# Causal attention of a one-core kernel: masking on GpSimd, values two units behind, and loads by group

## The chip, the core and the metric

The kernel runs on one core of a Trainium2 chip. The metric is the device time of one execution in microseconds. TensorE (PE) multiplies into PSUM, VectorE (DVE), ScalarE (ACT) and GpSimd (POOL) work elementwise, SyncE (SP) issues transfers. Each engine runs its own instructions in order and waits for others on semaphores.

## The reference

Two layers over x of (2, 2048, 256): a state-space layer, and an attention and expert layer. Only the attention of the second is touched:

```python
q = (x @ Wq.T).reshape(b, t, 16, 16).transpose(0, 2, 1, 3)
latent = layernorm(x @ Wdkv.T, ln_g, ln_b)
k = (latent @ Wuk.T) ...; v = (latent @ Wuv.T) ...
q = apply_rope(q); k = apply_rope(k)
scores = einsum('bhqd,bhkd->bhqk', q, k) / sqrt(16)
scores = where(causal, scores, -inf)
out = einsum('bhqk,bhkd->bhqd', softmax(scores), v)
```

with b = 2, t = 2048, 16 heads of 16 dimensions.

## The kernel before

The kernel is a row of phases. Phase `latents` computes q, k (each cut into three bf16 parts) and v by blocks of 512 tokens and stores them in DRAM (`scr["qs"]`, `scr["ks"]`, `scr["v"]`). Phase `attention` (line 1219) reads them back, phase `attention_out` multiplies by Wo.

Attention works on eight groups g (two batches by four groups of HQ = 4 heads). A group has four blocks qb of 512 queries, and block qb has 4(qb+1) key tiles kt of 128 keys: 40 units (qb, kt). The last four units of each block (kt >= 4 qb) are diagonal: units 0 to 3, 8 to 11, 20 to 23 and 36 to 39; in the d-th of them only 512 - 128 d query columns are computed.

Every score is computed twice. S1 (`scores`, line 1346) gives 128 queries by up to 512 keys, in PSUM tiles p1 (two buffers, one per head in turn); VectorE takes the maximum of each row (`largest`, line 1490). When a block is through, VectorE splits the negated maxima into three bf16 parts (`split`, lines 1498 to 1506), TensorE turns them (`maxima`, line 1358) and ScalarE copies them into rows 96 to 98 of the q tile (line 1437, four copies). S2 (line 1408) then gives 128 keys by up to 512 queries with the maximum already subtracted, in p2[0] (heads 0, 1) and p2[1] (heads 2, 3); ScalarE takes the exponential into pt (line 1469), and `values` (line 1369) multiplies by v with a column of ones, so that the sum of the weights comes along, into po. S1 runs 19 units ahead of S2 (LAG = 21 of 40), over the border of the groups. The mask of the diagonal is a matmul of an identity with a tile of -1e30: line 1349 for S1, line 1412 for S2.

After a block's last value ScalarE takes po into ob (`take`, line 1443), TensorE spreads the sum over the partitions (`sums`, line 1376, into the same PSUM tile pr as the maxima), ScalarE makes den, ln and reciprocal (lines 1449 to 1452), GpSimd divides with one Newton step (lines 1326, 1328: five operations) and issues four stores of 32 KB (line 1332).

The order on TensorE is written out by hand. In body n, heads of S1 are interleaved with S2 and the values of the unit before: s0, T0, s1, T1, s2, V(n-1), M or S, s3. Maxima stand in bodies 6, 22, 26 and 34, sums in 5, 13, 25 and behind the last body, where V(39) stands too. pt has two buffers, ob and the others one. The loops: three turns of two groups each, then two groups written out; all engines but GpSimd and SP share this form.

SP issues the loads (lines 1299 to 1304): per group 25, three of q and three of k for each head (rows repeated for the products of bf16 parts) and v in runs of 512 B. TensorE waits for all 25 of group 0 before its first S1. Before that VectorE and GpSimd clear or fill rows 96 to 127 of the eight k and eight q tiles (lines 1511, 1311).

Of the kernel before, what the change touches and what calls it, by code (L numbers as in the profile page):

```python
# [7 lines left out]
F32 = mybir.dt.float32  # L8
# [20 lines left out]
NH, HD, LAT = 16, 16, 128  # L29
VW = 32  # L30
# [1017 lines left out]
def latents(nc, alloc, w, h_t, scr):  # L1048
# [15 lines left out]
    vt = sb("la_vt", [P, SUB, NH, VW])  # L1064
# [12 lines left out]
    with nc.Block() as block:  # L1077

        @block.gpsimd
        def _(pool):  # L1080
# [3 lines left out]
            pool.memset(vt[:, :, :, HD], 1.0).then_inc(ready, 1)  # L1084
# [14 lines left out]
        def _(sp):  # L1099
# [4 lines left out]
            for b in range(B):  # L1104
                with sp.Fori(0, NB) as i:
                    n = b * NB + i
                    col = bass.ds(b * L + i * BLK, BLK)
                    for u, name in enumerate(("qs", "ks")):
                        sp.wait_ge(lo_done, n * 2 + u + 1 + LO_AHEAD)
                        for part in range(3):  # L1110
                            sp.dma_start(scr[name][part, :, col].rearrange("(k p) t -> p k t", p=P), parts[u][:, part])\
                              .then_inc(q_st[u], 16)
                        if u == 0:
                            sp.wait_ge(v_out, (n + 1) * SUB)
                            sp.dma_start(scr["v"][bass.ds(b * L + i * BLK, BLK)].rearrange("(a p) h c -> p a h c", p=P),
                                         vt[:]).then_inc(v_st, 16)
# [40 lines left out]
        def _(act):  # L1157
# [7 lines left out]
            for b in range(B):  # L1165
                with act.Fori(0, NB) as i:
# [9 lines left out]
                    for a in range(SUB):  # L1176
                        act.wait_ge(o_mm, n * SUB + a + 1)
                        act.activation(vt[:, a, :, 0:HD], po.rearrange("p (h c) -> p h c", c=HD), ACT.Copy)\
                           .then_inc(v_out, 1)
# [39 lines left out]
def attention(nc, alloc, w, scr):  # L1219
# [4 lines left out]

# [3 lines left out]
    ks = [[sb(f"at_k{p}{j}", [P, L], BF16) for j in range(HQ)] for p in range(2)]  # L1231
    qs = [[sb(f"at_q{p}{j}", [P, L], BF16) for j in range(HQ)] for p in range(2)]
# [6 lines left out]
    pt = [sb(f"at_p{u}", [P, HQ, BLK]) for u in range(2)]  # L1239
    ob, den, lnd, rec, first, error, lack = (sb(f"at_{n}", [P, BLK]) for n in "ob den lnd rec first error lack".split())  # L1240
# [6 lines left out]
     newton, on_done) = (  # L1247
        sem(f"at_{n}") for n in "consts s1 mx cut s_lo t_mm t_out s2 e pv ob b_mm den rec newton on".split())
    ones_in, zeros_in = ([sem(f"at_{n}{p}") for p in range(2)] for n in ("ones", "zeros"))
    q_in = [sem(f"at_q_in{p}") for p in range(2)]  # L1250
    on_st = [sem(f"at_on_st{u}") for u in range(2)]
# [5 lines left out]
    LAG = 21  # L1257
    LEAD = NU - LAG
    LOAD = (HQ * 6 + 1) * 16

    E_AHEAD, S1_AHEAD, PV_AHEAD, FREE = 2, 2, NU + 1, 1


    maxima_at = {(last_of[qb] + 2 + LAG) % NU: (qb, (last_of[qb] + 2 + LAG) // NU) for qb in range(QB)}
    maxima_at = {n: (qb, 1 - late) for n, (qb, late) in maxima_at.items()}
    sums_at = {last_of[qb] + 2: qb for qb in range(QB - 1)}

    def maxima_out(n, more):

        return max([QB * mg + qb + 1 for k, (qb, mg) in maxima_at.items() if k < n and (more or mg == 0)] + [1])  # L1270

    def groups(body):

        def of(eng):
            with eng.Fori(0, G // 2 - 1) as m:
                for p in range(2):
                    body(2 * m + p, p, m, True)
            for p in range(2):
                body(G - 2 + p, p, G // 2 - 1, p == 0)
        return of  # L1280

    with nc.Block() as block:

        @block.sync
        def _(sp):
            for tile, name in ((idb, "idb"), (later, "later"), (dsel, "dsel")):
                sp.dma_start(tile[:], w[name]).then_inc(consts, 16)
            for b in range(B):
                cols = slice(b * L, (b + 1) * L)
                with sp.Fori(0, NH // HQ // 2) as m:  # L1290
                    for p in range(2):
                        hq = 2 * m + p
                        g = b * (NH // HQ) + hq
                        sp.wait_ge(pv_mm, g * NU - NU + PV_AHEAD)
                        for j in range(HQ):
                            rows = bass.ds(hq * (HQ * HD) + j * HD, HD)
                            for s, r in enumerate((0, 3, 5)):
                                part = slice(r * HD, (r + 3 - s) * HD)
                                sp.dma_start(qs[p][j][part, :],
                                             scr["qs"][s, rows, cols].unsqueeze(0).broadcast_to([3 - s, HD, L]))\  # L1300
                                  .then_inc(q_in[p], 16)
                                sp.dma_start(ks[p][j][part, :],
                                             scr["ks"][0:3 - s, rows, cols]).then_inc(q_in[p], 16)
                        sp.dma_start(vs[p][:], scr["v"][b * L:(b + 1) * L, bass.ds(hq * HQ, HQ), :]
                                     .rearrange("(t p) h c -> p t h c", p=P)).then_inc(q_in[p], 16)

        @block.gpsimd
        def _(pool):
            for p in range(2):
                for j in range(HQ):  # L1310
                    pool.memset(qs[p][j][P - 32:P, :], 0.0).then_inc(zeros_in[p], 1)
            pool.sem_inc(on_done, FREE)
            for b in range(B):
                with pool.Fori(0, NH // HQ) as hq:
                    for qb in range(QB):
                        k = (b * (NH // HQ) + hq) * QB + qb
                        pool.wait_ge(rec_done, k + 1)

                        pool.wait_ge(on_st[qb % 2], ((b * (NH // HQ) + hq) * (QB // 2) + qb // 2) * (HQ * 16))

                        for x, (o, i0, i1, op) in enumerate(((first, ob, rec, ALU.mult), (error, den, rec, ALU.mult),
                                                             (lack, first, error, ALU.mult),
                                                             (error, first, lack, ALU.subtract))):
                            if x >= 2:
                                pool.wait_ge(newton, 4 * k + x)
                            pool.tensor_tensor(o[:], i0[:], i1[:], op).then_inc(newton, 1)  # L1326
                        pool.wait_ge(newton, 4 * k + 4)
                        pool.tensor_tensor(on[qb % 2][:], first[:], error[:], ALU.add).then_inc(on_done, 1)
                        pool.wait_ge(on_done, k + 1 + FREE)
                        for j in range(HQ):  # L1330
                            rows = bass.ds(hq * (HQ * HD) + j * HD, HD)
                            pool.dma_start(scr["at"][rows, b * L + qb * BLK:b * L + (qb + 1) * BLK],
                                           on[qb % 2][32 * j:32 * j + HD, :]).then_inc(on_st[qb % 2], 16)
# [4 lines left out]
        def _(pe):  # L1338
            def scores(g, p, x, heads):
# [4 lines left out]
                for j in heads:  # L1344
                    pe.wait_ge(mx_done, (g * NU + x) * HQ + j - 1 + S1_AHEAD)
                    last = pe.matmul(p1[j % 2][:, 0:width], qs[p][j][0:6 * HD, q0:q0 + P],  # L1346
# [704 lines left out]
```

## Time and profile before

| | us |
|---|---|
| median of 3 runs | 3399.32 (3393.08 to 3399.34) |
| profiled execution | 3397.49 |
| its span | 3395.8 |
| attention, first to last instruction | 1739 to 2872 |

Busy in the span: PE 2556.3, DVE 2186.8, ACT 1740.4, POOL 1218.8 us; mean granted clock 0.883. A clock of 1.00 is 2.4 GHz, 0.50 is 1.2 GHz. In a timeline the first number is the start from the span's beginning, the second the time taken, and the bracket names how long the engine was idle before and what released it. Ends of matmuls are modelled; starts are the better reading.

### The profile page before, as it was taken

How to read it: one execution, taken by the hardware profiler on the slowest of the kernel's cores; microseconds unless marked ns; L12 is line 12 of the kernel's file. 1: busy time of each engine (PE TensorE's matmuls, PEld its weight loads, DVE VectorE, ACT ScalarE, POOL GpSimd, SP SyncE). 2: the span in 40 equal slices, each digit the busy share in tenths (PEclk: the TensorE clock that was granted, in tenths of full speed). 3: DMA queues.
4: the chain of work that ended last, by engine and by line, in shares of the span. 5: the costliest groups of instructions: out<-in, count | busy, mean ns of one | idle time of the engine just before them, and what ended most of it. 6: DMA issues, size and time to landing. Idle time of an engine off the chain costs nothing. (4 is left out here: it accounts for less than half of the span.)

```text
span 3395.8 us, 50755 instructions
## 1 busy us (share of the span) xinstructions
PE 2556.3 (75%) x14954; PEld 1513.7 (45%) x14955; DVE 2186.8 (64%) x3720; ACT 1740.4 (51%) x3543; POOL 1218.8 (36%) x864
## 2 busy tenths in 40 slices
PE   5788537777777788726717998998999996629993
PEld 2333227777777677613302333333333331516662
DVE  6665459999999998165437776776777771432222
ACT  3333388887888783231202666766666665301220
POOL 0101137767676776424540221221221322250003
PEclk9999759998998989868856999999999998759997
DMA  3333355656565653512231010110110100431113
GB/s 128 113 115 124 126 116 113 126 114 120 115 132 110 125 108 73 166 38 93 93 108 55 6 55 24 37 55 17 42 55 9 51 6 5 166 121 33 34 32 110
DMA packets 233444, 277.37 MB, mean 82 GB/s; under 512 B 26176, under 2 KB 180416, under 8 KB 228256
## 3 DMA queue, kind: packets, MB, share of 16 engines
q1 hardware_dynamic: 224400, 257.87, 29.1%
q0 software_dynamic: 8848, 17.18, 1.7%
q8 instruction: 87, 1.43, 0.2%
q14 instruction: 109, 0.89, 0.1%
HBM read 179.03 MB, written 95.95 MB: 81 GB/s over the span
## 5 line engine op out<-in xcount | busy, mean ns | idle before, releaser
L1490 DVE TENSOR_REDUCE at_pmx<-at_p 128x1 f32<-128x512 f32 (+3 forms) x1280 | 725.0, 607 | 302.8 <-PE at_p L1346 149.1
L1469 ACT ACTIVATE at_p<-at_p 128x1024 f32<-128x1024 f32 (+3 forms) x640 | 543.9, 893 | 274.0 <-PE at_p L1412 144.7
L875 POOL TENSOR_TENSOR sc_ring<-sc_ring,sc_ct 128x1024 f32<-128x1024 f32 x256 | 560.3, 2188 | 300.4 <-DVE sc_ring L801 300.4
L828 DVE TENSOR_TENSOR_SCAN sc_ring<-sc_ring,sc_inp 128x1088 f32<-128x1088 f32 x256 | 616.6, 2409 | 0.1
L681 PE MATMUL sc_py<-sc_ring,sc_ident 128*128 128x128 f32 x4096 | 560.8, 295 | 4.5 <-POOL sc_ring L875 4.5
L1346 PE MATMUL at_p<-at_k,at_q 96*128 96x512 bf16 (+3 forms) x1280 | 432.6, 367 | 149.5 <-DMA at_v<-scr_v 75.2
L681 PEld LDWEIGHTS sc_py<-sc_ring,sc_ident 128*128 128x128 f32 x4096 | 522.9, 205 | 5.4 <-POOL sc_ring L875 4.7
L665 PE MATMUL sc_inp<-sc_diag,sc_ut 96*128 96x272 bf16 (+4 forms) x1536 | 186.0, 260 | 243.0 <-DVE sc_ring L828 213.0
L1408 PE MATMUL at_p<-at_q,at_k 128*128 128x512 bf16 (+3 forms) x1280 | 358.1, 351 | 9.6 <-ACT at_p L1469 8.6
L1346 PEld LDWEIGHTS at_p<-at_k,at_q 96*128 96x128 bf16 x1280 | 115.8, 98 | 542.7 <-DVE at_pmx L1490 417.4
L732 ACT ACTIVATE sc_ring<-sc_dl,sc_decay 128x256 f32<-128x256 f32 x768 | 335.9, 499 | 0.0
L1326 POOL TENSOR_TENSOR at_first<-at_ob,at_rec 128x512 f32<-128x512 f32 x32 | 40.7, 1271 | 816.9 <-ACT at_rec L1452 816.9
L1369 PE MATMUL at_po<-at_p,at_v 128*32 128x512 f32 (+3 forms) x2560 | 301.7, 543 | 0.0
L665 PEld LDWEIGHTS sc_inp<-sc_diag,sc_ut 96*128 96x128 bf16 x1536 | 124.9, 104 | 301.6 <-DVE sc_ring L828 234.5
L801 DVE TENSOR_SCALAR sc_ring<-sc_ring 128x768 f32<-128x768 f32 x256 | 165.2, 645 | 30.0 <-ACT sc_ring L732 30.0
L1408 PEld LDWEIGHTS at_p<-at_q,at_k 128*128 128x128 bf16 x1280 | 116.8, 98 | 106.2 <-ACT at_p L1469 44.2
L1903 DVE TENSOR_TENSOR ex_hid<-ex_ph,ex_b 128x512 f32<-128x512 f32 x70 | 48.4, 691 | 159.4 <-PE ex_ph L1767 159.4
L730 ACT ACTIVATE sc_ring<-sc_dl,sc_ten,sc_decay 128x256 f32<-128x256 f32 x256 | 137.1, 593 | 5.6 <-DMA sc_dl<-scr_dl 4.2
L1736 POOL DMA_INDIRECT ex_back<-scr_chosen,ex_slot x32 | 30.3, 947 | 301.7 <-DMA scr_chosen<-ex_ys 292.2
L1815 ACT ACTIVATE ex_ht<-ex_pt,ex_norm 128x128 f32<-128x128 f32 x70 | 21.9, 364 | 211.9 <-PE ex_pt L1755 211.9
L1767 PE MATMUL ex_ph<-ex_w,ex_ht 128*128 x280 | 128.8, 603 | 1.3 <-ACT ex_ht L1815 0.9
L1785 PE MATMUL ex_py<-x,ex_hid_t 128*128 x560 | 126.8, 379 | 0.9 <-ACT ex_hid_t L1822 0.9
(235 smaller groups left out, 3735.8 us busy)
## 6 DMA issues: line engine op xcount, KB each, us to landing
sc_ct<-scr_ct SPq DMA_DIRECT2D x32, 1024.0 KB, 7.2
sc_ut<-scr_ut SPq DMA_DIRECT2D x192, 128.0 KB, 5.3
sc_diag<-scr_dg SPq DMA_DIRECT2D x192, 68.0 KB, 5.1
scr_ut<-pj_ut SPq DMA_DIRECT2D x24, 512.0 KB, 3.8
scr_zs<-pj_zs SPq DMA_DIRECT2D x8, 1024.0 KB, 4.5
scr_xc<-pj_xc SPq DMA_DIRECT2D x8, 1024.0 KB, 4.9
scr_dl<-pj_dl SPq DMA_DIRECT2D x8, 1024.0 KB, 4.6
sc_dl<-scr_dl SPq DMA_DIRECT2D x16, 512.0 KB, 8.8
```

The lines of the kernel that those rows point to most:

```text
L665: mm = pe.matmul(inp[b][:, x:y], ut[v][:, c % (NC_ // 2), b, d * P:(d + 1) * P], diag[v][:, c % (NC_ // 2), b, x - lo:y - lo], start=True, ...
L681: mm = pe.matmul(out[:, d % 2, :, half * 4:half * 4 + 4, :], ident[:], g.rearrange("p c b t -> p b c t"), start=n == 0, stop=n == NS - 1)
L730: act.activation(out, step, ACT.Relu, scale=decay[:, x:x + 1], bias=ten[:]).then_inc(exp_done, 1)
L732: act.activation(out, step, ACT.Exp, scale=decay[:, x:x + 1]).then_inc(exp_done, 1)
L801: dve.tensor_scalar(own, own, DA_MIN, None, ALU.max).then_inc(clip_done, 1)
L828: dve.tensor_tensor_scan(flat, flat, inp[b][:, 0:WS], 0.0, ALU.mult, ALU.add).then_inc(scan_done, 1)
L875: pool.tensor_tensor(g, g, own, ALU.mult).then_inc(c_done, 1)
L1346: last = pe.matmul(p1[j % 2][:, 0:width], qs[p][j][0:6 * HD, q0:q0 + P], ks[p][j][0:6 * HD, kc * BLK:kc * BLK + width], start=True, stop=k ...
L1369: last = pe.matmul(po[32 * j:32 * j + 32, dk * P:], vs[p][:, kt, j, :], pt[n % 2][:, j, dk * P:], start=kt == 0, stop=n == last_of[qb])
L1408: last = pe.matmul(p2[s][:, j % 2, dk * P:], ks[p][j][:, kt * P:(kt + 1) * P], qs[p][j][:, qb * BLK + dk * P:(qb + 1) * BLK], start=True, ...
L1469: act.activation(pt[n % 2][:, 2 * s:2 * s + 2, dk * P:], p2[s][:, :, dk * P:], ACT.Exp, scale=float(HD) ** -0.5).then_inc(e_done, 1)
L1490: dve.tensor_reduce(pmx[:, qb % 2, a, j, kc:kc + 1], p1[j % 2][:, 0:width], AX.X, ALU.max)\
```

## The change

- S2's mask matmul goes. GpSimd sets the weights above the diagonal to zero in pt, behind the exp, with `affine_select` over 4 heads by 128 columns, for each of the 16 diagonal units of a group. Values of a diagonal unit wait for it.
- pt has four buffers. Body n is s0, T0, s1, V(n-2), s2, T1, s3, then S or M. The values of units 38 and 39 run in the next group's bodies 0 and 1.
- ob, den and rec have two buffers. Takes stand behind the exps of bodies 5, 13, 25 and 1 of the next group. Sums stand in bodies 3 (of the group before), 9, 15, 29, maxima in 6, 21, 26, 34. ScalarE's copies of maxima and its den, ln and reciprocal are put singly behind the exps of the next two units. GpSimd divides behind the masks of units 3, 11, 15 and 29.
- q and k tiles hold the four heads side by side; q, k and v are laid out in DRAM by batch and group, so that a group's loads are 7 and v comes in runs of 8 KB. Group 0 is loaded in pieces: columns 0 to 511 (12 loads), then 512 to 2047 (12 loads) with v; q on SP's queue and k on ScalarE's. Units 0 to 3 of S1 wait for the first pieces alone. The first S1 no longer waits for the fills; GpSimd fills the second k tile. The weights and the rope tables are permuted on the host to match.
- Group 0 is written out, then three turns of two groups, then group 7.

```diff
-    pt = [sb(f"at_p{u}", [P, HQ, BLK]) for u in range(2)]
+    PTS = 4
+    pt = [sb(f"at_p{u}", [P, HQ, BLK]) for u in range(PTS)]
...
+        def load_piece(eng, name, tile, cols, done):
+            b, rows = group_of(0)
+            for s, r in enumerate((0, 3, 5)):
+                for c in range(3 - s):
+                    eng.dma_start(tile[(r + c) * HD:(r + c + 1) * HD, :, cols[0]:cols[1]],
+                                  scr[name][s if name == "qs" else c, b, rows, cols[0]:cols[1]]
+                                  .rearrange("(d j) t -> d j t", j=HQ)).then_inc(done, 16)
...
+            for c, cols in enumerate(PIECES):
+                load_piece(sp, "qs", qs[0], cols, first_in[c])
+            load_values(sp, 0, 0, first_in[1])
...
+            def mask(g, n):
+                qb, kt = units[n]
+                dk = kt - SUB * qb
+                pool.wait_ge(e_done, (g * NU + n) * 2 + 2 + E_AHEAD)
+                pool.sem_inc(to_mask, 1)
+                own = pt[n % PTS][:, :, dk * P:(dk + 1) * P]
+                pool.affine_select(own, own, [[0, HQ], [1, P]], ALU.is_ge, 0.0, 0, -1).then_inc(masked, 1)
...
-                            if kt >= SUB * qb:
-                                last = pe.matmul(p2[s][:, j % 2, dk * P:(dk + 1) * P], idb[:], later[:, 1, :],
-                                                 start=False, stop=True)
...
+                    if ahead:
+                        scores(*first, 0)
+                    if kt == 0:
+                        maxima_read(g, qb)
+                    transposed(g, p, n, 0)
+                    if ahead:
+                        scores(*first, 1)
+                    if follows:
+                        values(*behind)
+                    if ahead:
+                        scores(*first, 2)
+                    transposed(g, p, n, 1)
+                    if ahead:
+                        scores(*first, 3)
...
             def values(g, p, n):
+                if n in cut_no:
+                    pe.wait_ge(masked, g * ND + cut_no[n] + 1)
+                else:
+                    pe.wait_ge(e_done, (g * NU + n) * 2 + 2 + E_AHEAD)
                 if kt == 0:
                     pe.wait_ge(ob_done, g * QB + qb + FREE)
...
+            def take(g, qb, after):
+                act.wait_ge(pv_mm, after)
+                act.wait_ge(on_done, g * QB + qb - 1 + FREE)
+                act.activation(ob[qb % 2][:], po[:], ACT.Copy).then_inc(ob_done, 1)
```

## Rows read from the trace of the kernel before

**Rows 1.** Busy time by windows: PE, PEld, DVE, ACT, POOL; clock, DMA share, GB/s

```profile
1739.00:1794.00 55.00, 0.20 (x3) 0.23 (x4) 14.61 (x9) 1.28 (x1) 14.02 (x8) 0.50 0.27 83
...
1975.10:2108.60 133.50, 120.42 (x794) 43.47 (x793) 94.89 (x183) 86.05 (x114) 38.59 (x41) 0.98 0.14 40
...
2500.30:2628.00 127.70, 118.08 (x793) 42.88 (x792) 94.19 (x181) 85.92 (x114) 33.24 (x36) 1.00 0.13 39
...
2755.40:2860.20 104.80, 96.39 (x665) 31.14 (x664) 48.33 (x92) 79.14 (x102) 33.24 (x36) 1.00 0.03 6
```

**Rows 2.** Timeline of a full unit (start us, us, engine, line, op)

```profile
2801.87 1.06 PE L1369 MATMUL at_po<-at_p,at_v 128*32 128x512 f32 x8
...
2802.86 0.61 PE L1346 MATMUL at_p<-at_k,at_q 96*128 96x512 bf16 x2
...
2803.29 2.52 DVE L1490 TENSOR_REDUCE at_pmx<-at_p 128x1 f32<-128x512 f32 x4 [0.63 <-PE at_p L1346]
...
2803.31 0.60 PE L1408 MATMUL at_p<-at_q,at_k 128*128 128x512 bf16 x2
...
2803.94 1.99 ACT L1469 ACTIVATE at_p<-at_p 128x1024 f32<-128x1024 f32 x2 [1.16 <-PE at_p L1408]
...
2804.70 0.38 PE L1346 MATMUL at_p<-at_k,at_q 96*128 96x512 bf16 x1
...
2805.01 1.06 PE L1369 MATMUL at_po<-at_p,at_v 128*32 128x512 f32 x8
```

**Rows 3.** Timeline, TensorE around the sums of block 0

```profile
2120.42 0.43 PE L1369 MATMUL at_po<-at_p,at_v 128*32 128x128 f32 x8
...
2124.08 1.06 PE L1369 MATMUL at_po<-at_p,at_v 128*32 128x512 f32 x8
...
2128.18 1.06 PE L1369 MATMUL at_po<-at_p,at_v 128*32 128x512 f32 x8
...
2131.55 1.06 PE L1369 MATMUL at_po<-at_p,at_v 128*32 128x512 f32 x8
...
2133.37 0.39 PE L1408 MATMUL at_p<-at_q,at_k 128*128 128x512 bf16 x1 [0.22 <-ACT at_p L1469]
...
2135.15 1.06 PE L1369 MATMUL at_po<-at_p,at_v 128*32 128x512 f32 x8
```

**Rows 4.** Timeline, TensorE at the end of a group

```profile
2623.08 0.64 PE L1369 MATMUL at_po<-at_p,at_v 128*32 128x256 f32 x8
...
2630.63 1.06 PE L1369 MATMUL at_po<-at_p,at_v 128*32 128x512 f32 x8
```

**Rows 5.** Timeline, a mask matmul of S2 and the next matmul

```profile
2815.92 0.22 PE L1412 MATMUL at_p<-at_later,at_idb 128*128 128x128 bf16 x1
...
2815.98 0.38 PE L1408 MATMUL at_p<-at_q,at_k 128*128 128x512 bf16 x1
```

**Rows 6.** Timeline and transfer rate (1739 to 1800, 40 slices) at the start

```profile
1741.91 1.76 DVE L1511 MEMSET at_k<- 32x2048 bf16 x1 [0.38 <-issue]
...
1793.80 0.26 PE L1346 MATMUL at_p<-at_k,at_q 96*128 96x128 bf16 x1 [75.20 <-DMA at_v<-scr_v]
...
1794.28 0.49 DVE L1490 TENSOR_REDUCE at_pmx<-at_p 128x1 f32<-128x128 f32 x2 [37.00 <-PE at_p L1349]
...
1803.55 0.18 DVE L1498 TENSOR_REDUCE at_neg<-at_pmx 128x16 f32<-128x16 f32 x1
...
1846.55 1.02 ACT L1469 ACTIVATE at_p<-at_p 128x1024 f32<-128x1024 f32 x1 [13.08 <-PE at_p L1412]
...
GB/s 21 86 32 62 118 59 59 73 81 105 107 70 67 81 70 51 67 97 59 81 78 75 54 54 118 175 301 227 57 54 54 48 49 44 67 77 105 81 75 116
```

**Rows 7.** GpSimd instructions: ns min/median/max; or busy us, mean ns

```profile
L1326 POOL TENSOR_TENSOR at_first<-at_ob,at_rec x32: 1256/1274/1283, 1865.6 to 2863.1; 128x512 f32<-128x512 f32 x32
...
L1311 POOL MEMSET at_q<- x8: 1799/1799/1800, 1739.2 to 1751.4; 32x2048 bf16 x8
...
L1332 POOL DMA_DIRECT2D scr_at<-at_on x128 | 64.2, 502 | 29.0 <-POOL at_on L1328 21.0 <-issue 0.9
```

More of the change, by code:

```diff
@@ L1238, in attention @@
     msp = sb("at_msp", [P, 2, SUB, HQ, 32], BF16)
[L1239 to L1240 removed]
+    PTS = 4
+    pt = [sb(f"at_p{u}", [P, HQ, BLK]) for u in range(PTS)]
+    ob, den, rec = ([sb(f"at_{n}{u}", [P, BLK]) for u in range(2)] for n in "ob den rec".split())
+    lnd, first, error, lack = (sb(f"at_{n}", [P, BLK]) for n in "lnd first error lack".split())
     on = [sb(f"at_on{u}", [P, BLK]) for u in range(2)]
@@ L1256, in attention @@
     last_of = {qb: SUB * (qb + 1) * (qb + 2) // 2 - 1 for qb in range(QB)}
[L1257 to L1270, printed above, removed]
+    LEAD = 19
@@ L1312, in _ @@
-            pool.sem_inc(on_done, FREE)
[L1313 to L1333, printed above, removed]
@@ new lines, in _ @@
+            for j in range(HQ):
+                pool.memset(qs[0][P - 32:P, j, :], 0.0).then_inc(zeros_in[0], 1)
+            for j in range(HQ):
+                pool.memset(qs[1][P - 32:P, j, :], 0.0).then_inc(zeros_in[1], 1)
+            for j in range(HQ):
+                pool.memset(ks[1][P - 32:P, j, :], 1.0).then_inc(ones_in[1], 1)
+            pool.sem_inc(on_done, FREE)
+            for g in range(G):
+                for n in range(NU):
+                    if n in cut_no:
+                        mask(g, n)
+                    if n in scaled_at:
+                        back, qb = scaled_at[n]
+                        if g + back >= 0:
+                            normalize(g + back, qb)
@@ L1430, in _ @@
+                if x == SUB:
+                    pe.wait_ge(first_in[1], (2 * 6 + 1) * 16)
+                for j in range(HQ):
+                    scores(0, 0, x, j)
+                if x == last_of[0] + 2:
+                    maxima(0, 0)
+                if x == last_of[1] + 2:
+                    maxima_read(0, 0)
+                    maxima(0, 1)
+            for p in range(2):
+                pe.wait_ge(ones_in[p], HQ)
+                pe.wait_ge(zeros_in[p], HQ)
             groups(body)(pe)
+            for n in range(NU - 2, NU):
+                values(G - 1, 1, n)
@@ L1456, in _, with body @@
             act.sem_inc(ob_done, FREE)
-            for p in range(2):
-                act.wait_ge(zeros_in[p], HQ)
-            for qb in range(QB):
-                if last_of[qb] + 2 < LEAD:
-                    maxima(0, 0, qb)
-            def body(g, p, m, more):
+            act.wait_ge(zeros_in[0], HQ)
+            for qb in range(2):
+                for j in range(HQ):
+                    maximum_out(0, 0, qb, j)
+            act.wait_ge(zeros_in[1], HQ)
+            def body(g, p, new, more, m):
                 for n, (qb, kt) in enumerate(units):
```

316 lines of the change are left out of this document (181 added, 135 removed).

## The prediction

> **What bounds the kernel now.** I read the busy time by windows first, then the timeline of one unit of attention, then the bodies around a running sum, then the start of the stage. The change touches attention (1739 to 2872 us of the span) and, in layout only, the stage before it. Attention has two parts. For 55 us nothing but loads and memsets runs: TensorE does 0.20 us of work and the loads move 83 GB/s at 0.27 of the DMA engines [rows 1]. Then eight groups of 40 units follow, 127.7 us each when undisturbed, with TensorE busy 118.08, VectorE 94.19, ScalarE 85.92 and GpSimd 33.24 of it at full clock; two groups that begin behind a jump back of the loops cost 133.5 [rows 1]. The last group, whose second half has no S1 beside it, takes 104.8 [rows 1].
>
> What holds a unit is not TensorE's busy time but a ring of TensorE and VectorE. Call the parts of a body s0 to s3 (S1 of head j, line 1346), T0 and T1 (S2, line 1408), V (values, line 1369), S (sums, line 1376), M (maxima, line 1358). In a full unit V starts at 2801.87, s3 follows at 2802.86 (1.0 us of V), VectorE reduces from 2803.29 (0.43 later), s2 of the next body waits for two reduces until 2804.70 (1.41), V follows at 2805.01 (0.31): 3.14 us a turn [rows 2]. The T's lie inside the time of the two reduces, so shortening them is worth nothing there. Where S1 is narrow (diagonal units of the look-ahead), TensorE's own sum is the bound.
>
> **The start.** Before, the first S1 waits for all 25 loads of group 0, the last being v: 1793.80, the first reduce 1794.28 [rows 6]. After, units 0 to 3 of S1 need only 12 pieces of 64 KB (columns 0 to 511), six each on SP's and ScalarE's queue. VectorE's own path is then the bound: it clears msp (half as long, under 0.9) and four ks tiles, where the second of eight began at 1741.91, 2.14 behind the first (1.76 and 0.38 of issue) [rows 6]; so the first reduce is due near 1748.6. Of units 0 to 3 the reduces took 1794.28 to 1803.55 and the split 1.0 [rows 6], so unit 4 is due at 1759. It needs the other 12 pieces (2.36 MB) and v (1.05 MB), 4.2 MB with the first pieces. The transfer rate in this stretch was 44 to 118 GB/s while q and k came, and 301 at v's peak [rows 6]. The q and k loads of before name two or three source copies as their slowest dimension; the pieces name 16 rows. I take 200 to 300 GB/s, near v's row: landing between 1757 and 1764. At the slow end, 90 GB/s, it is 1788. First exp was at 1846.55, 52.3 behind the first reduce [rows 6]; after: 1748.6 + 52.3 = 1801, plus 0 to 5 of waiting, taken as 2: 1803. **Gain 43.5 us**, with the slow loads 16. The ramp ran at clock 0.50, the lower level of 1.2 GHz, but VectorE bounds it. No row shows a DMA issued by ScalarE: twelve at SP's price or with the queue full hold ScalarE for 5 to 35 us; its first copy of maxima is wanted by TensorE only at unit 13 of the ramp, some 35 us in, so I take 0.
>
> The Trainium skill, "DMA: Bandwidth & Descriptors", section "Why a DMA increments its semaphore by 16 and not by 1", says that a transfer is spread over the largest number up to 16 that divides the slowest dimension of both sides. By that, the old q and k loads use 3 or 2 engines and the pieces 16; the 0.27 share and the jump to 301 GB/s in v agree.
>
> **A group, mechanism by mechanism.** The new body is s0 T0 s1 V s2 T1 s3 [S or M], with V two units behind. The full ring is V, s2, two reduces, s1, V: the same 1.0 + 0.43 + 1.41 + 0.31, so **a plain full unit stays at 3.14**. What changes is what is hung into it. V to V around the sums of block 0 reads 3.66, 4.10, 3.37, 3.60 [rows 3]:
> - The split (five small VectorE steps, 1.0 us). Before it delays s2 and so V: 3.66 where a 128-wide V (0.36) would give 2.50, some 1.1; four a group, 4.4. After, the next V needs only the reduces ahead of the split, and a full V hides it. Two of the four (block 2's and next block 0's) meet the 128-wide V behind them, where VectorE has no slack: about 1.0 each stays; the others 0.05 and 0.45. Sum 2.5. Gain 1.9.
> - S: 4.10, +0.96. After, it stands behind s3, partly inside the reduces; its four places cost 0.55, 0.35, 0.65, 0.95 = 2.5 against three at 0.96 = 2.9. Gain 0.4.
> - M: 3.37, +0.23, four times. After, behind s3 where s0 waits anyway. Gain 0.9.
> - ScalarE's lump of den, ln, rec and four copies of maxima: T0 waits at 2133.37 and the body takes 3.60 [rows 3], about 0.45; such places sum to 1.3. After, one step stands behind each exp: 1.83 + 1.2 us fits in 3.14. One place stays (T of unit 24 needs the four copies), 0.25. Gain 1.05.
> - The end of a group drains: from V of unit 38 (2623.08) to V of unit 0 (2630.63), 7.55 us [rows 4]. In the ring two such bodies (V 256 and 128 wide) are some 5.0. Gain 2.55.
> - The new wait: V of a block's first unit is queued on TensorE one body behind the take. From T1: 0.63 to ScalarE (2803.31 to 2803.94 [rows 2]), 0.91 the exp, 0.60 the take, 0.1 the signal, 2.25; V is due 1.94 behind T1. Three times 0.3, and 0.9 at the group's start, where bodies are short. s2, T1, and so VectorE and ScalarE, queue behind it. Loss 1.8.
> - The 64 S2 mask matmuls: 0.055 us each (2815.92 to 2815.98, the next T [rows 5]), 3.5 us of TensorE, but only those in narrow bodies count: 1.3. V of narrow units moves one body on, to wider S1, and gives 1.1 back. Gain 0.2.
>
> Sum 5.2; with ends of 2 and 8, as each ring may slip by 0.1 in some thirty bodies. I take **5.1 a group**, 122.6.
>
> **GpSimd's masks.** 16 a group on 128x512 (4x128 a partition), D us each. No select is in the trace. Nearest rows: a two-input step on the same size 1.27, and a memset of four times the length 1.80, so 0.45 [rows 7]. I take 0.6 to 1.3, and as outer end twice the two-input step, 2.5. From T1 of the unit: 0.63 + 0.97 + 0.3 of signals + D, against 3.6 or more until its V two bodies on: hidden up to D = 1.7 at the tightest reading and 2.2 body by body. For a run of four masks 13.8 us lie between the first unit's V slot and the V of the fourth three bodies on, less 2.5 until the first exp is done: (13.8 - 2.5)/4 = 2.8. A division is five steps of 1.27 and four DMA issues, 9.3 us on GpSimd [rows 7]; behind masks 3 and 11 it ends near units 8 and 15, ahead of masks 8 and 20, with about 1 us to spare at unit 8. Four reduces took 2.52 from 2803.29 [rows 2] with a GpSimd step beside them, and as long without one, so VectorE pays nothing. Cost 0.
>
> **The rest.** Later loads: the same bytes, issued in 7 instead of 25, wanted 20 units (60 us) after their start; the first set took 35: hidden, and without that cover 1 us for 1 us. The layouts of q, k, v keep runs of 1 and 2 KB in the stores; 0, within 2 either way. The jumps: two, 5.8 each [rows 1], as before. Group 0 lacks one S and one take: gain 6.5. Group 7: its first half is half a group, 2.6; in the second V no longer waits for the exp right ahead of it and two lumps of ScalarE and a sum are spread, which I estimate from the 0.45 and 0.96 above and 0.1 a body at 4.5; the mask of unit 39 adds D + 0.3 = 1.1 to the tail: gain 6. Five more semaphores to clear: under 1.
>
> **Sum.** 43.5 + 6.5 + 6 x 5.1 + 6 = 86.6. The profiled execution took 3397.5 (span 3395.8 and 1.7 around it): 3311. The median of the runs is 1.8 higher: **3312**.
>
> **Rivals.**
> - A: the masks bind. Place: V of units 3, 11, 23, 39, on TensorE, with s2 and T1 behind. From D = 2.8 a run costs 4(D - 2.8), and 32 runs use up 87 us at D = 3.5. At D = 5, four times the two-input row, 32 x 8.8 = 282 us: 3594. Against it: 0.88 us per 1000 elements for memset and 2.5 for two inputs [rows 7]. 0.06. The Trainium skill, "GPSIMD Engine Reference", section "Elementwise — side-by-side cycle accounting", gives about 12 cycles an element for data-dependent branches, which at its 1.2 GHz would be an estimated 5.1 us; its figure for plain bodies of two operations would give 0.44. No run here shows either.
> - B: the pieces load at the old 90 GB/s; gain 16 instead of 43.5: 3339. For it: they still write to 16 partitions at a time. 0.10.
> - C: the order gives nothing (takes wait longer, or TensorE idles behind new waits), only the start: 3312 + 43 = 3355. 0.10.
> - D: the jump is no longer paid behind a drained ring and costs half, and takes are free: 3312 - 7 - 12 = 3293. 0.06.
> - Forecast, 3300 to 3325: 0.68.
>
> 0.2% is about what a measurement of this kernel can tell: A past D = 3.5 is slower, 0.06; A's crossing of zero is 0.01; the rest is faster, 0.93. The range of 3295 to 3343 takes in the forecast and B.
>
> **What would show it.** First reduce near 1749 and first exp near 1803; full units still at 3.14 and V to V near 3.5 at sums; no drain at a group's end; V of a block's first unit waiting for the take (line of `ob`); masks of 0.6 to 1.3 with no wait of TensorE on them. Wrong if the masks are over 2.8, if the first pieces are late, or if full units leave 3.14.

## The result

The changed kernel takes **3375.36 us** (median; 3373.73 to 3380.24) against 3398.26 (3393.08 to 3399.34) for the kernel before, measured beside it: ratio 0.9938, 95% interval 0.9921 to 0.9955. That is 23 us faster, where 87 were forecast; the time lies above the range of 3295 to 3343. The profiled execution took 3373.7 (span 3372.0, clock 0.882) against 3397.5 (span 3395.8).

Busy time by windows, kernel after, in the columns of [rows 1]: the start, groups 0, 1, 2 and 6, and group 7 up to its last values:

```profile
1735.70:1807.90 72.20, 43.60 (x119) 10.49 (x121) 53.10 (x92) 5.98 (x9) 21.01 (x12) 0.50 0.61 111
1807.90:1933.70 125.80, 113.94 (x700) 37.26 (x709) 96.56 (x180) 85.93 (x108) 35.18 (x43) 0.98 0.03 9
1933.70:2063.60 129.90, 114.53 (x718) 39.81 (x728) 96.96 (x181) 88.00 (x112) 43.26 (x52) 0.99 0.15 37
2063.60:2200.60 137.00, 117.52 (x718) 40.46 (x728) 97.51 (x181) 87.99 (x112) 43.24 (x52) 0.96 0.15 36
2596.90:2726.30 129.40, 114.48 (x718) 39.42 (x728) 96.90 (x181) 88.01 (x113) 43.25 (x52) 0.99 0.15 38
2726.30:2833.20 106.90, 95.43 (x613) 28.35 (x623) 50.08 (x94) 81.45 (x104) 43.25 (x52) 0.98 0.03 6
```

The start is shorter, as forecast. The groups are not: TensorE's busy time fell from 118 to 114.5 us a group, but a group still takes 126 to 137 us, where 122.6 was forecast. The difference to the forecast, from first exp to first exp, in microseconds:

| stretch | before | forecast | after | late by |
|---|---|---|---|---|
| stage start (1739.2; after 1735.7) to first exp | 107.4 | 63.9 | 72.2 | 8.3 |
| group 0 | 128.6 | 122.1 | 125.8 | 3.7 |
| groups 1 to 6 | 780.3 | 749.7 | 792.5 | 42.8 |
| group 7, first exp to last values | 103.6 | 97.6 | 106.9 | 9.3 |
| last values to the end | 536.8 | 536.8 | 538.8 | 2.0 |

The last column adds up to 66.1. The stage began 3.5 us earlier (the phase ahead had begun 3.2 earlier), which leaves 62.6 of the 62.8 by which the profiled time missed.

What TensorE waited for between 1900 and 2834, kernel after (total us, times, longest):

```profile
PE at_p L1385 <- DVE at_pmx L1579: 46.2, 79, 2.2
PE at_p L1385 <- DMA at_v<-scr_v: 23.3, 5, 5.5
PE at_po L1429 <- ACT at_ob L1520: 9.2, 28, 0.9
...
PE at_p L1397 <- ACT at_q L1514: 5.0, 7, 2.6
...
PE at_po L1429 <- POOL at_p L1337: 0.6, 2, 0.4
```

Masks and takes are small, as forecast. The second row is new: five waits of 3.7 to 5.5 us for the load of the next group, one each in groups 1, 2, 3, 5 and 6. Timeline of the issue in group 1, and of the first instruction that needs it:

```profile
1936.84 0.75 SPq L1296 DMA_DIRECT2D at_q<-scr_qs  x1
...
1940.68 0.42 SPq L1312 DMA_DIRECT2D at_v<-scr_v  x1
...
2000.41 0.23 PE L1385 MATMUL at_p<-at_k,at_q 96*128 96x128 bf16 x1 [4.20 <-DMA at_v<-scr_v]
```

The other stretch that is long, in group 4: GpSimd's division steps and VectorE's split at unit 32, with the S1 that waits for it:

```profile
2433.91 1.27 POOL L1349 TENSOR_TENSOR at_error<-at_first,at_lack 128x512 f32<-128x512 f32 x1
2434.03 0.19 DVE L1587 TENSOR_REDUCE at_neg<-at_pmx 128x16 f32<-128x32 f32 x1
...
2434.25 0.99 DVE L1589 CAST at_msp<-at_neg 128x16 bf16<-128x16 f32 x1
...
2435.26 1.26 POOL L1351 TENSOR_TENSOR at_on<-at_first,at_error 128x512 f32<-128x512 f32 x1
2435.28 1.28 DVE L1591 TENSOR_TENSOR at_res<-at_neg,at_msp 128x16 f32<-128x16 f32 x1
2436.59 0.20 DVE L1593 CAST at_msp<-at_res 128x16 bf16<-128x16 f32 x1
2436.83 0.23 DVE L1595 TENSOR_TENSOR at_msp<-at_res,at_msp 128x16 bf16<-128x16 f32 x1
...
2437.68 0.39 PE L1385 MATMUL at_p<-at_k,at_q 96*128 96x512 bf16 x1 [2.24 <-DVE at_pmx L1579]
```

A step of sixteen elements, 0.2 us elsewhere, takes 0.99 and 1.28, and each ends as GpSimd's step in progress ends (2435.18 and 2436.52). The reduce over the same tiles in between is not held. TensorE then waits 2.24. Body 33, counted from the first exp of its unit to that of the next, takes 6.2 us here and 5.5 to 6.7 in the seven groups; the seven bodies ahead of it take 2.6 to 3.6.

### The profile page after: what moved, and what is told of

Read it like the earlier page. It is cut to its first block and busy times, and to the rows that moved or that the text cites. A ratio compares the mean times of both kernels' runs of the same rounds, so it can differ in the third digit from the quotient of the medians.

```text
span 3372.0 us, 48701 instructions
## 1 busy us (share of the span) xinstructions
PE 2530.3 (75%) x14356; PEld 1487.5 (44%) x14443; DVE 2200.8 (65%) x3716; ACT 1754.6 (52%) x3543; POOL 1306.1 (39%) x996
## 5 line engine op out<-in xcount | busy, mean ns | idle before, releaser
L1551 ACT ACTIVATE at_p<-at_p 128x1024 f32<-128x1024 f32 (+3 forms) x640 | 570.2, 896 | 339.2 <-PE at_p L1397 321.4
L1385 PE MATMUL at_p<-at_k,at_q 96*128 96x512 bf16 (+3 forms) x1280 | 469.4, 370 | 146.2 <-DVE at_pmx L1579 58.1
L1385 PEld LDWEIGHTS at_p<-at_k,at_q 96*128 96x128 bf16 x1280 | 124.5, 97 | 604.0 <-DVE at_pmx L1579 472.9
L1397 PE MATMUL at_p<-at_q,at_k 128*128 128x512 bf16 (+3 forms) x1194 | 329.5, 353 | 11.9 <-ACT at_q L1514 5.4
L1337 POOL TENSOR_SCALAR_AFFINE_SELECT at_p<-at_p 128x512 f32<-128x512 f32 x128 | 81.2, 634 | 418.5 <-ACT at_p L1551 418.5
L1349 POOL TENSOR_TENSOR at_first<-at_ob,at_rec 128x512 f32<-128x512 f32 x32 | 40.6, 1268 | 307.7 <-ACT at_rec L1531 307.7
L1823 POOL DMA_INDIRECT ex_back<-scr_chosen,ex_slot x32 | 30.6, 956 | 301.9 <-DMA scr_chosen<-ex_ys 292.5
```

What stands on the lines that cost most here:

```text
L1385: last = pe.matmul(p1[j % 2][:, 0:width], qs[p][0:6 * HD, j, q0:q0 + P], ks[p][0:6 * HD, j, kc * BLK:kc * BLK + width], start=True, stop=k ...
L1397: last = pe.matmul(p2[s][:, j % 2, dk * P:], ks[p][:, j, kt * P:(kt + 1) * P], qs[p][:, j, qb * BLK + dk * P:(qb + 1) * BLK], start=True, ...
L1551: act.activation(pt[n % PTS][:, 2 * s:2 * s + 2, dk * P:], p2[s][:, :, dk * P:], ACT.Exp, scale=float(HD) ** -0.5).then_inc(e_done, 1)
```

## The experiments

Two theories came out of this. Late loads: a group's load now starts later and takes longer, and TensorE waits for it. Hold: small VectorE steps wait for the GpSimd step in progress, and TensorE waits for them. A third disagreement is the rate of the first loads. Each run is given with its ratio to the kernel before, which was run beside it on the same chip; the kernel after stands at 0.9938.

**Loads per head again.** Same tiles and layout; the q and k of a later group come by head, 24 transfers of 4 KB rows instead of six of 16 KB rows.

```diff
-    LOAD = 7 * 16
+    LOAD = 25 * 16
...
+            for j in range(HQ):
+                for s, r in enumerate((0, 3, 5)):
+                    part = slice(r * HD, (r + 3 - s) * HD)
+                    eng.dma_start(qs[p][part, j, :],
+                                  scr["qs"][s, b, rows].rearrange("(d j) t -> d j t", j=HQ)[:, j, :]
+                                  .unsqueeze(0).broadcast_to([3 - s, HD, L])).then_inc(done, 16)
...
```

> Part undone: the loads of groups 1 to 7 go back to 25 a group, one head each, in runs of 4 KB; all else as in the changed kernel. Theory Late: TensorE stands 3.7 to 5.5 us in five groups before unit 21 because a group's load, now issued 3 us behind the group's first exp instead of 9 us ahead of it, takes 58 to 64 us in 16 KB packets (median 0.84 to 0.97 us each) where 59 are there. By its packet half, 4 KB runs bring back the 53 us of before: last packet near 56 us behind the group's start, wait of TensorE on at_v gone in groups 1 to 6, 25 to 29 us faster than the changed kernel, about 3348. Rival Release: it is the later issue alone and the packets are innocent: the load still takes about 60 and 3375 stays.

Measured: 3351.24 us (3349.14 to 3352.8), ratio 0.9855, interval 0.9839 to 0.9871. The load took 51 us instead of 58 to 64 and no wait for it is left. So the fewer and longer transfers themselves cost some 28 us by the ratios (0.0083 of 3399), 24 by the medians.

**One transfer for each 16 rows.** q and k in twelve transfers, each of 16 partitions by 16 KB.

```diff
-    LOAD = 7 * 16
+    LOAD = 13 * 16
...
-                part = slice(r * HD, (r + 3 - s) * HD)
-                eng.dma_start(qs[p][part].rearrange("p j t -> p (j t)"),
-                              scr["qs"][s, b, rows].rearrange("(d j) t -> d (j t)", j=HQ)
-                              .unsqueeze(0).broadcast_to([3 - s, HD, HQ * L])).then_inc(done, 16)
...
+                for c in range(3 - s):
+                    for name, tile in (("qs", qs[p]), ("ks", ks[p])):
+                        eng.dma_start(tile[(r + c) * HD:(r + c + 1) * HD].rearrange("p j t -> p (j t)"),
+                                      scr[name][s if name == "qs" else c, b, rows]
+                                      .rearrange("(d j) t -> d (j t)", j=HQ)).then_inc(done, 16)
```

> The loads of groups 1 to 7 become 12 transfers of 16 rows each, with runs of 16 KB, and v: 13 a group. Theory Spread: the old form keeps q and k on three or two of the 16 engines, 53 to 80 GB/s; 16 rows go over 16 engines and are limited at their destination, some 130 GB/s as the first pieces showed, so 3.1 MB take 24 us and v 3: the load is over 30 us behind its issue, no wait in any group, about 3348 as in the run with 25 loads. Rival Port: 16 partitions at a time are slower still with long packets and the load takes 60 us or more: 3375 or slower.

Measured: 3348.02 us (3347.22 to 3351.59), ratio 0.9849, interval 0.9832 to 0.9865. Windows over one group's load, of after, of the loads per head and of this one (columns of [rows 1]; the last two are the share of the 16 DMA engines and GB/s):

```profile
1937.00:1997.00 60.00, 54.90 (x341) 18.94 (x344) 45.94 (x84) 42.64 (x56) 29.28 (x34) 1.00 0.31 76
...
1943.00:1994.00 51.00, 46.75 (x288) 16.13 (x290) 39.84 (x72) 36.39 (x49) 21.65 (x26) 1.00 0.28 89
...
1939.00:1970.00 31.00, 28.06 (x179) 9.97 (x178) 24.27 (x45) 22.23 (x33) 12.09 (x16) 1.00 0.98 140
```

The load is down to 31 us, at a DMA share of 0.98 instead of 0.31, and it is worth no more than 51 (0.9849 against 0.9855, inside the noise): once a load is in time, its speed is worth nothing. **Late loads is shown.** It was worth 0.0083 to 0.0089 of 3398, 28 to 30 us. The Trainium skill, "DMA: Bandwidth & Descriptors", section "Why a DMA increments its semaphore by 16 and not by 1", has the rule that the prediction quotes (engines by the divisor of the slowest dimension); the shares of 0.31 and 0.98 agree. The prediction drew on it for the first loads and didn't put the same question to the later ones.

**Sums of block 2 three bodies earlier.** Kernel after with its sums in body 26 instead of 29, maxima of the next block 0 in 29; GpSimd's division then ends before unit 32.

```diff
-    maxima_at = {6: (0, 2), 21: (0, 3), 26: (1, 0), 34: (1, 1)}
-    sums_at = {3: (-1, 3), 9: (0, 0), 15: (0, 1), 29: (0, 2)}
-    scaled_at = {3: (-1, 3), 11: (0, 0), 15: (0, 1), 29: (0, 2)}
+    maxima_at = {6: (0, 2), 21: (0, 3), 29: (1, 0), 34: (1, 1)}
+    sums_at = {3: (-1, 3), 9: (0, 0), 15: (0, 1), 26: (0, 2)}
+    scaled_at = {3: (-1, 3), 11: (0, 0), 15: (0, 1), 26: (0, 2)}
...
```

> One order changed: the sums of block 2 go from body 29 to 26, the maxima of the next group's block 0 from 26 to 29, so that GpSimd's division is over before VectorE's split behind unit 32. Theory Hold: in the changed kernel a small VectorE step between SBUF tiles (lines of the split) waits for the GpSimd step in progress: 0.99 instead of 0.20 and 1.28 instead of 0.18 in each group, and body 33 takes 6.4 where a split alone gives 3.5. Here these steps are back at 0.2, body 33 is at 3.5, 2 to 3 us a group less, some 17 in seven groups: 3358. Rival: the long body 33 comes from another wait (pt, copies of maxima), and stays above 5 us with short steps; or the division collides with something else in units 28 to 31 and the time stays.

Measured: 3359.64 us (3355.87 to 3365.84), ratio 0.9884, interval 0.9866 to 0.9903. Body 33 fell from 5.5 to 6.7 us to 3.65, and the longest step of the split is 0.63 us. This moves TensorE's sums and GpSimd's division together, so it doesn't by itself say which of them mattered. The next one does.

**One step of GpSimd instead of five.** Nothing is moved; of block 2's division GpSimd does one multiplication, and the four steps of refinement are left out.

```diff
+                if qb == 2:
+                    pool.sem_inc(newton, 4)
+                    pool.tensor_tensor(on[u][:], ob[u][:], rec[u][:], ALU.mult).then_inc(on_done, 1)
...
-                                                     (error, first, lack, ALU.subtract))):
+                                                     (error, first, lack, ALU.subtract))[:0 if qb == 2 else 4]):
...
-                pool.tensor_tensor(on[u][:], first[:], error[:], ALU.add).then_inc(on_done, 1)
+                if qb != 2:
+                    pool.tensor_tensor(on[u][:], first[:], error[:], ALU.add).then_inc(on_done, 1)
```

> The changed kernel with one edit: of block 2's division GpSimd does one multiplication (attention times reciprocal) and leaves out the four steps that refine it; all sums, takes, maxima and loads stay where they are. Theory Hold: body 33 and the ones around it are long (6.4 us against 3.5) because VectorE's split at unit 32 is held by GpSimd's division steps. Then no step of the split at unit 32 is over 0.7 us (a mask may still hold one at unit 20 by 0.63), body 33 is 3.5 to 4.0, each of seven groups is 2 to 3 us shorter and the time is 3356 to 3361. Rival Crowd: body 33 is long because sums, maxima, a take and copies of maxima stand together in bodies 29 to 34, whatever GpSimd does: body 33 stays over 6, the time 3372 to 3378.

Measured: 3362.28 us (3352.93 to 3368.59), ratio 0.99, interval 0.9883 to 0.9916. The split's steps between 1900 and 2700 (busy us, mean ns), first kernel after, then this one:

```profile
L1589 DVE CAST at_msp<-at_neg 128x16 bf16<-128x16 f32 x24 | 12.1, 506 | 0.8
L1591 DVE TENSOR_TENSOR at_res<-at_neg,at_msp 128x16 f32<-128x16 f32 x24 | 11.0, 459 | 0.8
```

```profile
L1593 DVE CAST at_msp<-at_neg 128x16 bf16<-128x16 f32 x25 | 7.6, 304 | 0.9
L1595 DVE TENSOR_TENSOR at_res<-at_neg,at_msp 128x16 f32<-128x16 f32 x25 | 4.6, 185 | 0.9
```

The sums, takes and maxima stand as in the kernel after, and body 33 is 3.64 in all seven groups; bodies 26 to 32 are unchanged to 0.01 us. **Hold is shown**, and Crowd falls: it is GpSimd's steps beside VectorE's small ones. The time is a little above the 3356 to 3361 expected: 13 us below the kernel after by ratios and by medians. The four runs spread over 16 us and the profiled one is the fastest of them, so the 20.6 us by which its seven groups are shorter is the upper end. The 304 that stay are a mask over the CAST at unit 20 (0.63 us once a group); what that costs was not measured by itself. The Trainium skill, "SBUF — State Buffer", section "Who interferes with whom", says that VectorE and GpSimd share a port pair under an exclusive lock: a VectorE cast in a fast mode contends with GpSimd and one of the two waits for the other's whole instruction, a VectorE operation with two inputs in SBUF contends with a GpSimd instruction that reads SBUF, and on trn2 a reduce never contends. The 0.99, the 1.28 and the unheld 0.19 above agree.

**The masks back on TensorE.** Kernel after with S2's mask matmul as before and no masks on GpSimd.

```diff
-                                     qs[p][:, j, qb * BLK + dk * P:(qb + 1) * BLK], start=True, stop=True)
+                                     qs[p][:, j, qb * BLK + dk * P:(qb + 1) * BLK], start=True,
+                                     stop=kt < SUB * qb)
+                    if kt >= SUB * qb:
+                        last = pe.matmul(p2[s][:, j % 2, dk * P:(dk + 1) * P], idb[:], later[:, 1, :],
+                                         start=False, stop=True)
```

> Part undone: S2 is masked by TensorE's matmuls again and GpSimd masks nothing; values still two units behind. Theory of the prediction: the mask matmuls count only in narrow bodies, 1.3 us a group, so this is 8 to 10 us slower than the changed kernel, less 0.4 us a group at unit 20, where the trace shows a step of the split held 0.63 by a mask: net 5 to 8 slower, about 3381. Rival: waiting for GpSimd's masks costs more than the matmuls (TensorE waited 8.6 us for them in all): same or faster, 3370.

Measured: 3384.98 us (3380.84 to 3387.99), ratio 0.9954, interval 0.9937 to 0.997. GpSimd's masks are worth 0.0016 of 3398, some 5 us, or 9.6 by the medians (3384.98 against 3375.36). The intervals of the two ratios overlap, so the ratios alone don't settle even the sign; in the profiled executions the seven groups sum to 930.9 us against 918.3, and each of them is longer without GpSimd's masks. It speaks against rival A from the other side: the masks are no burden.

**Both edits together**: sixteen-row loads and sums in body 26.

> Both mended at once: loads of 16 rows (13 a group) and the sums of block 2 in body 26. If Late and Hold are separate causes, their gains add: the loads alone gave 27 us and the order 16 us against the changed kernel's 3375, so 3332. If the order's gain was in part a load that had more time, they add to less: 3340.

Measured: 3329.26 us (3326.77 to 3333.01), ratio 0.98, interval 0.9784 to 0.9816. The two gains (0.0089 and 0.0054) add up to 0.0143; together they gave 0.0138. Windows of groups 0 to 3:

```profile
1810.80:1932.80 122.00, 111.98 (x702) 36.90 (x711) 94.73 (x180) 85.91 (x109) 35.30 (x43) 0.99 0.02 4
1932.80:2055.80 123.00, 112.98 (x718) 39.03 (x728) 95.02 (x181) 88.06 (x113) 43.37 (x52) 1.00 0.27 40
2055.80:2182.10 126.30, 113.38 (x718) 39.02 (x728) 95.36 (x181) 88.14 (x113) 43.38 (x52) 1.00 0.27 39
2182.10:2306.20 124.10, 114.01 (x718) 39.19 (x728) 94.96 (x180) 87.98 (x113) 43.39 (x52) 0.99 0.26 39
```

This is near the group of the forecast: 123.0 in the clear against 122.6, and 3.3 plus 1.1 around a jump of the loops. Groups 0 to 6 sum to 869.4; the forecast for them was 871.8.

**The first loads, by band.** k's pieces in the order of bands 3, 4, 5, 0, 1, 2, so that the two queues write to other partitions at the same time.

```diff
+            bands = [(s, r, c) for s, r in enumerate((0, 3, 5)) for c in range(3 - s)]
+            for s, r, c in bands if name == "qs" else bands[3:] + bands[:3]:
```

> Only the order of the first loads is changed: ScalarE's queue loads the 16-row bands of k in the order 3, 4, 5, 0, 1, 2 while SP's loads those of q in 0 to 5; in the changed kernel both write the same 16 partitions at the same time. Theory Destination: 16 engines that write 16 partitions share too little of a path (packets of 3 KB took 0.34 to 0.46 us, total 108 to 160 GB/s, against 0.16 us for 4 KB in the kernel before): two bands at a time nearly double the rate, the first pieces land some 3 us earlier and v some 10 earlier, first exp 63 to 66 instead of 72.2 us behind the stage's start, 6 to 9 us faster than 3375. Rival Source: the limit is in reading or in descriptors; the landing of v stays at 30 us behind the stage's start and the time at 3375.

Measured: 3381.59 us (3377.48 to 3385.03), ratio 0.9947, interval 0.9931 to 0.9964. Unit 4 of S1 starts 30.6 behind the stage's start (29.75 in after), the first exp 73.1 (72.2). The order of the bands gives nothing. With both mends, it gave nothing either:

> The loads of 16 rows, the sums in body 26 and the bands in turn together. Expected 3332 less what the bands alone give (6 to 9 by Destination, 0 by Source): 3325 or 3332. A version that beats both kernels if the causes add.

Measured: 3331.21 us (3329.9 to 3334.92), ratio 0.9806, interval 0.979 to 0.9823, against 0.98 without it.

**The first loads, by spread.** That left two readings: each transfer is slow because its 16 rows lie on neighbouring partitions, or because of what it reads. On top of both mends, the rows go to every sixth partition; q and k are permuted alike, so their product is the same.

```diff
-                        eng.dma_start(tile[(r + c) * HD:(r + c + 1) * HD].rearrange("p j t -> p (j t)"),
+                        eng.dma_start(tile[r + c:6 * HD:6].rearrange("p j t -> p (j t)"),
...
-                    eng.dma_start(tile[(r + c) * HD:(r + c + 1) * HD, :, cols[0]:cols[1]],
+                    eng.dma_start(tile[r + c:6 * HD:6, :, cols[0]:cols[1]],
```

> On top of e5_both (3329.3 us; its group load takes 31 us from issue to last packet, the start's last 3 KB piece packet lands 24.6 us behind the stage's start, v lets unit 4 of S1 start 28.8 behind it, first exp 71.3 behind it). The only edit is where a 16-row transfer of q or k lands: on every sixth partition from 0 to 95 (row d of copy r on partition 6d + r) instead of 16 neighbouring ones. Both q and k are permuted alike, so the product over partitions is the same. Theory Spread: what holds the first loads at 110 to 150 GB/s, though 16 engines share each, is that a transfer writes to 16 neighbouring partitions (v, over 128 partitions, moved at over 350). Then the group load falls from 31 to 12 to 18 us, the pieces land by 14 to 17 us behind the stage's start, unit 4 starts at 20 to 23 (right behind unit 3), first exp at 62 to 66, and the time is 3321 to 3324. Rival Source: it is the reading side (64 KB pieces from neighbouring rows, and two queues on the same engines): nothing moves, load 31 us, first exp 71 to 73, 3329.

Measured: 3321.86 us (3316.57 to 3324.34), ratio 0.9777, interval 0.9761 to 0.9794: **the fastest version**, 53.5 us below the kernel after. Time from issue to landing of a 256 KB transfer of a later group, both mends, then with the spread:

```profile
at_q<-scr_qs SPq DMA_DIRECT2D x36, 256.0 KB, 13.7
at_k<-scr_ks SPq DMA_DIRECT2D x36, 256.0 KB, 15.5
```

```profile
at_q<-scr_qs SPq DMA_DIRECT2D x36, 256.0 KB, 6.6
at_k<-scr_ks SPq DMA_DIRECT2D x36, 256.0 KB, 7.2
```

And the windows from the start of the stage to the last piece, same order:

```profile
1739.50:1764.00 24.50, 7.51 (x32) 2.47 (x32) 15.67 (x26) 1.28 (x1) 21.00 (x12) 0.50 0.99 140
```

```profile
1736.50:1753.00 16.50, 5.78 (x27) 2.21 (x28) 12.17 (x18) 1.28 (x1) 16.47 (x10) 0.50 0.88 213
```

The pieces are through 8 us sooner, at 213 GB/s for 140, unit 4 of S1 starts 20.7 us behind the stage's start for 28.8, and the first exp comes 63.5 behind for 71.3. The load of a later group fell from 32 to 20 us (12 to 18 were expected), and the groups are no shorter for it. So **the destination held the first loads**, and the rival of the reading side falls. The band order failed for a reason that these runs don't show. The Trainium skill, "SBUF — State Buffer", section "Door 1: The DMA port swizzle", gives 104 GB/s for a 1 MiB transfer to partitions 0 to 15; in the run with one transfer for each 16 rows, the 16 KB packets to 16 neighbouring partitions moved at 114 GB/s (3.15 MB in 27.7 us). Its section "Can I just issue two DMAs to hit both halves?" says that a transfer at partition 0 and one at partition 64 measured only 6% over a single one; the bands lie elsewhere, but their miss points the same way.

## Why the prediction was wrong, and where it was right

The time lies 63 us above the forecast. Three steps of the prediction failed and account for most of it: the cover of the later loads (27.5 us), VectorE's price for GpSimd's steps (21.4) and the rate of the first loads (8.3). Group 7 is late by 9.3, which is in part open. What follows takes the parts that held first.

**Right: the ring.** Values, sums and maxima on TensorE in bodies 5 to 9 of group 0, kernel after:

```profile
1824.65 1.07 PE L1429 MATMUL at_po<-at_p,at_v 128*32 128x512 f32 x8 [0.28 <-ACT at_ob L1520]
...
1826.53 0.39 PE L1405 MATMUL at_pr<-at_idb,at_msp 128*128 128x128 bf16 x4
...
1827.80 1.07 PE L1429 MATMUL at_po<-at_p,at_v 128*32 128x512 f32 x8
...
1830.94 1.06 PE L1429 MATMUL at_po<-at_p,at_v 128*32 128x512 f32 x8
...
1834.08 1.06 PE L1429 MATMUL at_po<-at_p,at_v 128*32 128x512 f32 x8
...
1835.85 1.02 PE L1411 MATMUL at_pr<-at_ob,at_dsel 128*128 128x512 f32 x2
...
1837.46 1.06 PE L1429 MATMUL at_po<-at_p,at_v 128*32 128x512 f32 x8
```

A plain full unit is still 3.14 (1827.80 to 1830.94; [rows 2] has the same of before). Maxima are free (3.15), against 3.37 in [rows 3]. Sums cost 0.24 (3.38), against 0.96; 0.35 was forecast for them. The take holds values by 0.28; 0.3 was forecast. The drain of [rows 4] at a group's end is gone: V of unit 38 to V of unit 0 takes 5.07 where it took 7.55, and 5.0 was forecast. Once the first two faults below are mended, a group behind no jump takes 123.0 instead of 127.4 to 127.7: 4.4 to 4.7 gained of 5.1. That seven groups together meet the forecast (869.4 against 871.8) is in part luck, for the jumps gave back 5.0 us that the forecast didn't have (rival D did). The gain also lies late in the group: from the exp of unit 0 to that of unit 20 such a group takes 60.3 us before and after.

**Right: the masks.** GpSimd's rows over the eight groups (busy us, mean ns, idle):

```profile
L1337 POOL TENSOR_SCALAR_AFFINE_SELECT at_p<-at_p 128x512 f32<-128x512 f32 x128 | 81.2, 634 | 418.5 <-ACT at_p L1551 418.5
```

634 ns each, at the low end of the 0.6 to 1.3 that were bounded by [rows 7], less than a quarter of the 2.8 us at which rival A begins to cost; TensorE's matmuls waited 0.6 us in all for them, its weight loads 8.6 in 28 waits. Putting the mask back on TensorE made the traced groups longer, not shorter. The 12 cycles an element for data-dependent branches of the Trainium skill, "GPSIMD Engine Reference", section "Elementwise — side-by-side cycle accounting", which the prediction quoted, give by its estimate 5.1 us, eight times the 634 ns; the measurement decides.

**Wrong: "Later loads ... the first set took 35: hidden".** 35 us was the time over which SP issued the first set (1740.9 to 1776.2), not the time to its last packet: the prediction's own start of the first S1, 1793.80, which waited for that set, stands 53 us behind the first issue. In the profile of before a later set was issued at 2099.4 and landed at 2152.4: 53 us. It was issued 9 us ahead of the group's first exp and had some 20 to spare. In the new order values of units 38 and 39 run in the next group's bodies, so the buffers come free later, the issue is 3.1 us behind the first exp (1936.84), some 59 us ahead of need, and the load takes 58 to 64. The step compared the cover with the wrong number, and left both ends where they were although the change moves them. Price: 27.5 us over groups 1 to 6, by their lengths with and without it (3.5, 7.0, 6.4, 0.2, 7.5, 2.9). Its last clause, "without that cover 1 us for 1 us", was nearly right: 23.3 us of waits cost these 27.5.

**Wrong: "so VectorE pays nothing".** It was read off reduces from PSUM and then said of all of VectorE's work. The reduces indeed pay nothing, before and after; the split's steps, whose inputs lie in SBUF, do. In before, none of 160 steps was over 0.35 us; after, 22 are, and the 160 sum to 49.1 us instead of 32.5. So the term for the split, which took its 1.0 us for fixed, was too small for block 2's division. The forecast even checked where divisions end, but against masks, not against splits, and only for the first two. Price: 21.4 us over seven groups (run with late loads mended, against both mended; the edit between them also moves TensorE's sums).

**Wrong: "I take 200 to 300 GB/s".** Start, kernel after: ScalarE's twelve issues, the last fill, then the first S1 and unit 4:

```profile
1735.71 7.82 ACTq L1306 DMA_DIRECT2D at_k<-scr_ks  x12
...
1743.37 1.76 DVE L1600 MEMSET at_k<- 32x2048 bf16 x1 [0.38 <-issue]
...
1749.21 0.27 PE L1385 MATMUL at_p<-at_k,at_q 96*128 96x128 bf16 x1 [34.07 <-DMA at_q<-scr_qs]
...
1765.45 1.04 PE L1385 MATMUL at_p<-at_k,at_q 96*128 96x512 bf16 x2 [7.26 <-DMA at_v<-scr_v]
```

VectorE is through with its fills at 1745.1, and the first S1 waits for q until 1749.21: loads and not VectorE set it. Unit 4 was due 19.8 behind the stage's start (1759 from 1739.2) and came at 29.75; of that 4.6 is the first reduce (14.0 for 9.4), the rest the wait for the second pieces and v, whose first packet starts 25.1 behind the stage's start, as the last piece ends (25.6). The rate was 135 GB/s over the pieces. The row chosen, v's 301 GB/s, was a transfer to 128 partitions; the pieces write to 16, which rival B named as the argument for it. The first reduce to first exp took 58.2 instead of 52.3. Cost 8.3 us; the spread brings the first exp to 63.5 behind the stage's start, where 63.9 was forecast. Rival B had the right reason and, at 90 GB/s, too low a rate.

**Wrong: group 7 gains 6.** It lost 3.3. In its second half S1 is gone, and exps and values, kernel after, read:

```profile
2805.07 3.90 ACT L1551 ACTIVATE at_p<-at_p 128x1024 f32<-128x1024 f32 x4 [0.87 <-PE at_p L1397]
2805.39 1.06 PE L1429 MATMUL at_po<-at_p,at_v 128*32 128x512 f32 x8
...
2807.60 1.06 PE L1429 MATMUL at_po<-at_p,at_v 128*32 128x512 f32 x8
...
2809.56 1.06 PE L1429 MATMUL at_po<-at_p,at_v 128*32 128x512 f32 x8
```

Four exps run end to end, and the bodies alternate 1.97 and 2.20 as they did before. As I read it, T's and exps turn on p2's two buffers, and V never stood in that ring; the 0.1 a body that was estimated isn't there. The 3.3 lie in three places. The first twenty units take 60.5 us against 60.3 before, where half a group's gain (2.6) was put; more than half of a group's gain sits at its end, in the drain, and group 7 has none behind it. From the exp of unit 20 to that of unit 39 it is 44.4 against 42.7. From there to the last values it is 2.0 against 0.7: V's lag of two units and the last mask stand there. Why the first twenty gain nothing, and what costs the 1.7 behind them, wasn't tried.

**A small miss: the jumps.** "As before" would be 14.4 us for two (133.5 and 133.4, with 1.4 and 1.5 more in the groups behind them, over 127.7). With both mends they cost 3.3 and 1.1, 3.4 and 1.6: 9.4. Rival D had the jump at half and free takes; the takes aren't free.

Of the rivals, C (only the start gains, 3355) is nearest in time, and for another reason: the order gave 4.4 to 4.7 us a group, and two side effects took them back.

## What to carry to other kernels

A load is hidden as long as the time from issue to last packet is shorter than the time from issue to need; read both from the profile of before, and ask of every edit which of the two it moves. Before a step is put on GpSimd, or moved there, list what VectorE does in the same microseconds: here reduces didn't mind, small casts and two-input steps between tiles in SBUF waited until the GpSimd step in progress had ended, and one such wait in a ring is paid by every engine. Rows of a contraction can lie on any partitions, as long as both operands agree; use that to spread a narrow load.

## What the runs showed of the hardware

- A VectorE step of 0.18 to 0.20 us took up to 1.28 us beside GpSimd steps of 1.27: it ended as the GpSimd step in progress ended. In the fastest version a CAST took 1.64 us beside a GpSimd memset of 1.8.
- The time of the same 256 KB transfer depends on its partitions: 13.7 us to landing on 16 neighbours, 6.6 on every sixth, twelve in a row from one queue in both cases.
- Six q and k transfers of 16 KB rows took longer than 24 of 4 KB rows for the same bytes (58 to 64 us against 51), at DMA shares of 0.31 and 0.28: a 16 KB packet took 0.95 to 1.00 us in the mean, a 4 KB packet 0.19 to 0.21. At the median it is 0.62 to 0.73 (not the 0.84 to 0.97 of the first expectation) and 0.16, four of which are as long: the difference lies in the slow packets, 1.5 us at the median in the first 8 us of group 1's load. Why they are slow is not shown.
- An `affine_select` over 512 elements a partition took 634 ns, half of a GpSimd step with two inputs (1268).
